# Two expert sublayers around attention: slots that add their rows to the residual in DRAM, and weights read as float32 in both

**Trace summary.** One profiled execution on the slowest core, in us unless ns is written; L12 is line 12 of the kernel. 1 busy time (PEld: TensorE's weight loads), 2 busy tenths in 40 slices (PEclk: granted clock), 3 DMA queues, 4 the chain that ended last, 5 costly groups with the idle time before them and its releaser, 6 DMA issues. The chain is left out here.

```text
span 4588.3 us, 58653 instructions; the slowest of 8 cores (4411.5 to 4588.3 us)
## 1 busy us (share of the span) xinstructions
PE 3340.2 (73%) x17648; PEld 1663.8 (36%) x17648; DVE 1326.7 (29%) x3315; ACT 932.2 (20%) x1899; POOL 1641.9 (36%) x1637
## 2 busy tenths in 40 slices
PE   2525867677956868588847777754699999999990
PEld 2412323333422334233413333334344444444440
DVE  2401212111211212122245777433122222222223
ACT  1200111111101111111124666422111111111110
POOL 1254545545354455456321000012433333333332
PEclk9987988898978989789979999865799999999995
DMA  5287498891989856800074000242545423543208
GB/s 177 91 190 204 75 252 170 209 276 38 199 191 261 157 184 132 212 17 22 10 229 134 10 10 6 70 147 104 212 177 177 175 94 112 175 179 114 88 22 297
DMA packets 282905, 642.60 MB, mean 140 GB/s; under 512 B 161264, under 2 KB 161520, under 8 KB 260080
## 3 DMA queue, kind: packets, MB, share of 16 engines
q0 software_dynamic: 226448, 474.57, 40.3%
q1 hardware_dynamic: 56160, 164.28, 10.1%
HBM read 1586.65 MB, written 513.28 MB: 458 GB/s over the span
## 5 line engine op out<-in xcount | busy, mean ns | idle before, releaser
L636 PE MATMUL pGU<-ring,xT 128*128 128x512 bf16 x7480 | 1834.4, 390 | 281.1 <-DMA ring<-wexp,widx 196.9
L636 PEld LDWEIGHTS pGU<-ring,xT 128*128 128x128 bf16 x7480 | 742.5, 100 | 1207.0 <-issue 393.8
L657 PE MATMUL pO<-ring,hidT 128*128 128x512 bf16 x3740 | 992.9, 389 | 0.0
L357 POOL DMA_INDIRECT ring<-wexp,widx x759 | 752.0, 991 | 655.9 <-PE pO L657 333.0
L561 DVE COPY hidT<-pHT 128x256 bf16<-128x256 bf16 x935 | 272.9, 292 | 2377.0 <-PE pHT L645 1796.6
L408 ACT ACTIVATE sg<-pGU 128x256 f32<-128x256 f32 x935 | 357.6, 384 | 2710.3 <-PE pGU L636 2206.3
L357 POOL DMA_INDIRECT ring<-wbf,widx x429 | 424.2, 989 | 800.2 <-PE pO L657 790.1
L645 PE MATMUL pHT<-idb_sb,hid 128*128 128x128 bf16 x1870 | 261.8, 223 | 308.2 <-DVE hid L566 259.2
L566 DVE TENSOR_TENSOR hid<-sg,pGU 128x256 bf16<-128x256 f32 x935 | 393.1, 420 | 273.2 <-ACT sg L408 168.5
L657 PEld LDWEIGHTS pO<-ring,hidT 128*128 128x128 bf16 x3740 | 333.3, 100 | 233.9 <-issue 22.2
L645 PEld LDWEIGHTS pHT<-idb_sb,hid 128*128 128x128 bf16 x1870 | 181.4, 99 | 547.9 <-issue 343.1
(11 more groups left out here) (151 smaller groups left out, 2038.2 us busy)
## 6 DMA issues: line engine op xcount, KB each, us to landing
yexp<-ot SPq DMA_DIRECT2D x85, 512.0 KB
xg<-xsort SPq DMA_DIRECT2D x85, 256.0 KB
xres<-ring SPq DMA_DIRECT2D x32, 512.0 KB, 2.9
ring<-wexp,widx POOLq DMA_INDIRECT x759
xsort<-zero SPq DMA_DIRECT2D x46, 256.0 KB, 4.2
ring<-xin SPq DMA_DIRECT2D x16, 512.0 KB, 4.0
xb_a<-xres SPq DMA_DIRECT2D x16, 512.0 KB
x<-xb_a SPq DMA_DIRECT2D x16, 512.0 KB
```

The lines of the kernel that those rows point to most:

```text
L357: e.indirect_dma_start(ring0[:, lo:lo + CW], None, wrows, bass.IndirectOffsetOnAxis(widx[:, j:j + 1], axis=0), bounds_check=bound, oob_is_ ...
L636: ins = e.matmul(pGU[m % 2][:], xT[s % NX][:, k * 128:(k + 1) * 128], weights(g, k), start=(k == 0), stop=(k == DC - 1))
L657: ins = e.matmul(pO[s2 % 2][:, n * 512:(n + 1) * 512], hidT[i % 3][:, c * 128:(c + 1) * 128], weights(g2, GE // 512 + 2 * c + n), start=(g ...
```

**Old kernel.**

- time, median of 3 runs: 4619.6 us (4583.86 to 4734.16)
- the profiled execution's own time: 4589.83 us
- span of the profiled core (slowest of 8): 4588.3 us
- spans of the 8 cores: 4411.5 to 4588.3 us
- TensorE (PE) busy: 3340.2 us, 73%
- VectorE (DVE), ScalarE (ACT), GpSimd (POOL) busy: 1326.7, 932.2, 1641.9 us
- gate/up matmuls, L636: 7480, 1834.4 us
- weight loads ring<-wexp, on GpSimd: 759, 752.0 us
- weight stores wbf<-ring, on GpSimd: 253, 248.5 us
- DMA moved by the core: 642.60 MB, mean 140 GB/s

**Task.**

```python
def ffn(x, norm_weight, router_weight, gate_up_weight, down_weight, alpha):   # E = 8 experts, HID = 2816
    normed = rmsnorm(x) * norm_weight
    probs = softmax(einsum('bsd,ed->bse', normed, router_weight))
    topk_w, topk_idx = top_k(probs, 2)
    topk_w = topk_w / topk_w.sum(-1, keepdims=True)
    combine = (one_hot(topk_idx, E) * topk_w[..., None]).sum(-2)
    moe_out = 0
    for e in range(E):
        gate, up = split(normed @ gate_up_weight[e].T)
        moe_out += combine[..., e, None] * ((silu(gate) * up) @ down_weight[e].T)
    return x + clip(alpha, -0.5, 2.0) * moe_out

x = x + 0.5 * ffn(layernorm(x), ...)
x = x + attention(layernorm(x), ...)      # 8 heads, causal, with a geometric bias
x = x + 0.5 * ffn(layernorm(x), ...)
```

**Change tried.** Both sublayers work with W = 2 and read the float32 weights; `wbf`, `xres`, `yexp`, the gathers and the final stage are gone. The residual is written straight to the sublayer's output, and each slot scales its rows by the gate as it leaves PSUM and adds them to that output by an indirect DMA with an add. To know token and gate of a sorted row, each row of `xsort` is 16 bytes longer (two gates, a position, a token), and these 16 bytes are read back for all slots before VectorE's slot loop. The filling of `xsort` moves from the prologue into the tile loads of the first sublayer; for the second the 16 bytes are filled again during the attention's norm. Stores of residual tiles stand two tiles behind the loads instead of one. Unit 0's weights, always expert 0, are loaded by plain DMAs, most of them before routing is done.

```diff
-                e.wait_ge(s_z, 1)
-                for s in range(NROW // 128):
-                    e.dma_start(xsort.ap()[s * 128:(s + 1) * 128, :], zero[:]).then_inc(s_zd, 16)
-                e.wait_ge(s_zd, 16 * (NROW // 128))
+                e.wait_ge(s_in, 16 * len(loads))
...
                 def f_sync(e):
-                    for t in range(QT):
...
-                        if t >= 1:
-                            e.wait_ge(s_xr, t)
-                            e.dma_start(xres.ap()[(t - 1) * 128:t * 128, :], xr[(t - 1) % 2]
-                                        ).then_inc(s_xrd[(t - 1) % 2], 16)
+                    for t in range(QT + 2):
+                        if t < QT:
+                            if t >= 3:
+                                e.wait_ge(s_xr, t - 2)
+                                e.wait_ge(s_y32, t - 2)
+                            e.dma_start(xt[t % 3], src.ap()[t * 128:(t + 1) * 128, :]).then_inc(s_xt[t % 3], 16)
+                            if idx == 1:
+                                for s in range(3 * t, min(3 * t + 3, NSLOT)):
+                                    e.dma_start(xsort.ap()[s * 128:(s + 1) * 128, :], none[:].bitcast(I32)).then_inc(s_zd, 16)
+                        if t >= 2:
+                            e.wait_ge(s_xr, t - 1)
+                            e.dma_start(dst.ap()[(t - 2) * 128:(t - 1) * 128, :], xr[t % 2]
+                                        ).then_inc(s_xrd[t % 2], 16)
...
+                    e.dma_start(xext[:].rearrange("p (s c) -> p s c", c=4),
+                                xsort.ap().rearrange("(s p) c -> p s c", p=128)[:, :, D // 2:XW // 2]).then_inc(s_xe, 16)
...
+                    def first_weights(g):
+                        for q in range(npart):
+                            lo = g * GT + q * CW
+                            e.dma_start(ring0[:, lo:lo + CW], wexp.ap()[0, g, :, q * CW:(q + 1) * CW]
+                                        ).then_inc(s_ld[g], 16)
+
+                    def add_slot(s):
+                        e.wait_ge(s_ova, s + 1)
+                        e.wait_ge(s_ovd, s + 1)
+                        if s >= W:
+                            for i in range(2):
+                                e.wait_ge(s_os[i], 16 * (s // W))
+                        e.indirect_dma_start(
+                            dst.ap(), bass.IndirectOffsetOnAxis(token[:, s:s + 1], axis=0),
+                            ot[s % 2][:], None, bounds_check=tbound, oob_is_err=False,
+                            compute_op=ALU.add).then_inc(s_os[s % 2], 16)
...
-                    for u in range(NU):
+                    for u in range(1, NU):
                         for g in range(NGRP):
-                            if u >= 1:
-                                e.wait_ge(s_dn, step_of(u * W - 1, g) + 1)
-                                if keep:
-                                    e.wait_ge(s_kp[g], 16 * u)
+                            e.wait_ge(s_dn, step_of(u * W - 1, g) + 1)
...
-                        if keep:
-                            for g in range(NGRP):
-                                e.wait_ge(s_ld[g], 16 * npart * (u + 1))
-                                e.indirect_dma_start(
-                                    krows, bass.IndirectOffsetOnAxis(kidx[:, u * NGRP + g:u * NGRP + g + 1], axis=0),
-                                    ring0[:, g * GT:(g + 1) * GT], None,
-                                    bounds_check=kbound, oob_is_err=False).then_inc(s_kp[g], 16)
+                            if g == 1 and u >= 2:
+                                for s in range((u - 2) * W, (u - 1) * W):
+                                    add_slot(s)
+                    for s in range((NU - 2) * W, NSLOT):
+                        add_slot(s)
...
-                            e.copy(ot[v % 2][:, 0:512], pO[v % 2][:, 0:512]).then_inc(s_ova, 1)
+                            e.mul(ot[v % 2][:, 0:512], pO[v % 2][:, 0:512], gate[:, v:v + 1]).then_inc(s_ova, 1)
...
+                    e.wait_ge(s_xe, 16)
+                    e.tensor_tensor(one(gate[:]), xe[:, :, 2:3], one(k_sb_[:, K_R:K_R + NSLOT]), ALU.is_equal)
...
-        ffn_sublayer(1, xin, wexp, 3, K_B1, 2, True)
+        ffn_sublayer(1, xin, x1)
         attn_sublayer()
-        ffn_sublayer(2, x2, wbf, 1, K_B2, 1, False)
-        final_sublayer()
+        ffn_sublayer(2, x2, yout)
```

More of the change, by code:

```diff
@@ L35 @@
 NO_ROW = 1 << 20
-K_W8, K_J1, K_S, K_J2, K_B1, K_B2 = 0, 8, 24, 64, 80, 80 + 3 * NGRP
-NCONST = K_B2 + NGRP
 def units(W):
     return 2 * T // (128 * W) + E - 1
-NROW = 128 * max(units(1), 2 * units(2))
+W = 2
+NU = units(W)
+NSLOT = NU * W
+NROW = 128 * NSLOT
+K_W8, K_J, K_S, K_B, K_TOK = 0, 8, 24, 64, 64 + 3 * NGRP
+K_R = K_TOK + QT
+NCONST = K_R + NSLOT
+XW = D + 8
 def build_program():
@@ L116, in build_program @@
         s_in = sem("s_in")
-        s_z = sem("s_z")
         s_zd = sem("s_zd")
-        with nc.sbuf_tensor("zero", [128, D], BF16) as zero, nc.Block("prologue") as blk:
+        with nc.Block("prologue") as blk:
             def pro_sync(e):
@@ L148, in build_program, with ffn_sublayer @@
         ffn_sems = {}
-        def ffn_sublayer(idx, src, wsrc, npart, kbase, W, keep):
-            NU = units(W)
-            NSLOT = NU * W
+        def ffn_sublayer(idx, src, dst):
             NX = 2 * W
             NPT = NGRP * W
-            kj = K_J1 if W == 1 else K_J2
+            npart = 3
             sbl = ExitStack()
@@ L184, in ffn_sublayer @@
             widx = mk("widx", [128, NU * NP], I32)
-            kidx = mk("kidx", [128, NU * NGRP], I32) if keep else None
-            krows = wbf.ap().rearrange("e g p c -> (e g p) c")
-            wrows = wsrc.ap().rearrange("e g p (q c) -> (e g p q) c", q=npart)
+            xext = mk("xext", [128, NSLOT * 4], I32)
+            token = mk("token", [128, NSLOT], I32)
+            gate = mk("gate", [128, NSLOT], F32)
+            wrows = wexp.ap().rearrange("e g p (q c) -> (e g p q) c", q=npart)
             CW = GT // npart
@@ L202, in ffn_sublayer @@
             nwb_sb = scratch(6, 8192, D, F32)
-            yn = [scratch(8 + (2048 * i) // 12288, (2048 * i) % 12288, D, BF16) for i in range(QT)]
+            yn_all = scratch(8, 0, QT * XW, BF16)
+            yn = [yn_all[:, i * XW:(i + 1) * XW] for i in range(QT)]
             TE = QT * E
@@ L242, in ffn_sublayer @@
             s_sc = sem(f"s_sc_{idx}")
+            s_ext = fsem("s_ext")
+            s_xe = fsem("s_xe")
+            s_gate = fsem("s_gate")
             s_ld = [sem(f"s_ld{g}_{idx}") for g in range(NGRP)]
             s_xg = [fsem(f"s_xg{i}") for i in range(NX)]
-            s_kp = [sem(f"s_kp{g}_{idx}") for g in range(NGRP)] if keep else None
             s_xtr = fsem("s_xtr")
@@ L255, in ffn_sublayer @@
             s_ovd = fsem("s_ovd")
-            s_os = [fsem(f"s_os{i}") for i in range(2)]
+            s_os = [sem(f"s_os{i}_{idx}") for i in range(2)]
             N = NSLOT * NGRP
@@ L302, in f_sync @@
                     e.wait_ge(s_sc, 32 * QT)
                     def rows_in(s):
-                        e.dma_start(xg[s % NX][:], xsort.ap()[s * 128:(s + 1) * 128, :]).then_inc(s_xg[s % NX], 16)
+                        e.dma_start(xg[s % NX][:].bitcast(I32), xsort.ap()[s * 128:(s + 1) * 128, 0:D // 2]).then_inc(s_xg[s % NX], 16)
                     for s in range(NX):
                         rows_in(s)
-                    for u in range(-1, NU + 1):
-                        if u >= 1:
[L310 to L318, removed]
@@ L319, in f_sync @@
-                    e.wait_ge(s_os[0], 16 * ((NSLOT + 1) // 2))
-                    e.wait_ge(s_os[1], 16 * (NSLOT // 2))
+                    e.dma_start(xext[:].rearrange("p (s c) -> p s c", c=4),
+                                xsort.ap().rearrange("(s p) c -> p s c", p=128)[:, :, D // 2:XW // 2]).then_inc(s_xe, 16)
+                    for s in range(NX, NSLOT):
+                        e.wait_ge(s_xtr, s - NX + 1)
+                        rows_in(s)
                     e.wait_ge(s_xrd[0], 16 * (QT // 2))
@@ L325, in f_gpsimd @@
                 def f_gpsimd(e):
+                    bound = e.alloc_register(f"bound_{idx}")
+                    tbound = e.alloc_register(f"tbound_{idx}")
+                    e.reg_mov(bound, E * NGRP * npart * 128 - 1)
+                    e.reg_mov(tbound, T - 1)
+                    def first_weights(g):
[13 more added lines that the diff above has]
+                            compute_op=ALU.add).then_inc(s_os[s % 2], 16)
+                    for g in range(4):
+                        first_weights(g)
                     e.wait_ge(s_nwb, 16)
@@ L328, in f_gpsimd @@
                         e.wait_ge(s_y32, t + 1)
-                        e.tensor_tensor(yn[t], y32[t % 2], nwb_sb, ALU.mult).then_inc(s_yn, 1)
+                        e.tensor_tensor(yn[t][:, 0:D], y32[t % 2], nwb_sb, ALU.mult).then_inc(s_yn, 1)
                     e.wait_ge(s_yn, QT)
-                    e.wait_ge(s_pos, 1)
```

(143 more changed lines are left out.)

28 lines of the change are left out of this document (9 added, 19 removed).

**Effect.** Change in run time: -9.3%.

The changed kernel took 4255.53 us (median of 4 runs, 4163.51 to 4335.89) against 4676.88 us (4 runs, 4583.86 to 4797.48). Over the two fast executions of each kernel (4173.31 against 4601.73 us) the ratio is 0.907, with a 95% interval of 0.889 to 0.925: about 9% faster. The two profiled executions took 4163.51 and 4589.83 us.

A forecast was written before the change was run, and what follows sets the result against it. The expert loops were taken to bound the kernel where the change acts; -410 (first loop) + 345 (second) - 45 - 75 - 40 - 55 = -280 us gave 4340 us, range 4180 to 4520.

The forecast's parts named there:

- the second loop: Second feed-forward loop: from 1255 to about 1600 us, +345, with seven more slots and float32 weights.
- the end: After the last slot: the combining of 89 us goes, less some 15 for the last two adds, -75 us.
- The reading of the slow slots: First loop: 37 us a slot against 30, from GpSimd issuing eleven stores a unit and loads waiting for them.
- The term: First feed-forward loop: from about 2010 to about 1600 us without the weight stores, -410 us.
- seven more slots: Second loop: seven slots added, 7 x 31 = 217 us.
- expert changes: Both loops: an expert's 100 us load against two units of 63 us, some 15 us each, 100 a loop.
- The pieces of 16 bytes: Start of each loop: VectorE awaits these pieces before its loop, which may cost 30 us more in each.
- the zeroing ahead of the first loads: Kernel start: about 45 of 60 us of zeroing removed.
- shorter waits for input tiles: Tile loads: part of the 79 us wait goes, about 30 us, and 25 in the second sublayer.
- two combine operations a tile: Attention's norm: these operations removed, about 40 us.
- The other side: Whole kernel: slower by over 2%, chance 0.09; by its strongest way the time ends near 4950 us.
- strongest rival: Both loops: float32 loads and adds into DRAM hold each expert change up by 60 us, 630 us more, near 4950.

**Why the prediction was right.**

The prediction gave 4340 us with a range of 4180 to 4520, and 0.78 for faster by over 2%; 4255.53 us came out. The direction and the place were right; terms of the sum and one reading were not. On cores 0 to 3 the change took 297 us off, beside the 280 of the prediction's sum, but that agreement is partly luck: the second loop cost 85 us less than forecast and the end won 25 more, while the start of the two sublayers won 93 less.

*Main cause: the weight stores of the first sublayer.* The kernel before without these stores alone took 1363 us for its first loop from the end of the first unit, against 1736 us with them and 1379 us in the changed kernel. So all of the 357 us that this loop won are theirs, and most of what its first unit won: from the first gate/up matmul on it is 1890 us before, 1475 without the stores alone and 1472 in the changed kernel. Put back into the changed kernel, they cost 405 us; with the same instructions but no bytes 228 us; with the bytes but spread among the next unit's loads 345 us; the eleven issues a unit alone, empty and waiting for nothing, 68 to 82 us. Three things add up: GpSimd does its work in order, so that it waits for a new expert's last load to land before it stores, and only then loads for the next unit; 44 indirect DMAs of about 1.29 us, 57 us in all, leave it little slack in a unit of 60 us to catch up; and 17.3 MB of stores stand in the queue ahead of loads that are awaited though they move nothing, for which TensorE waited up to 45.7 us in one piece on core 0.

*The reading of the slow slots failed.* The prediction took 37 us a slot with an idle DMA, against 30 us in the second loop, for GpSimd's issue of eleven stores a unit, and for loads that wait for these stores. That stretch came from the slowest core, on the die whose units took 72 to 81 us; on cores 0 to 3 the same units took 60 us with the stores in place. In the stretch itself (core 7, 2000 to 2100 us) TensorE waits for no load, while GpSimd waits 26.2 us for TensorE to free groups, so that GpSimd's issue is not what holds these slots up. What the stores cost on cores 0 to 3 sat in the seven units with a new expert, 109 to 128 us long where the changed kernel has 60 to 79; there the second half of the reading, loads that wait for stores, was right. The term came out near all the same, and by luck: it forecast 2010 to 1600 us, -410, for the first loop with its first unit, and cores 0 to 3 show 1890 to 1472 us, -418, so that both lengths were some 120 us too long. What lengthens the units on that other die stays open. Every profiled kernel with eleven more indirect DMAs a unit has such a die and the changed kernel's profile has none, so a part of the stores in it is not excluded. (The kernel before without the stores has units of 73 us on cores 4 to 7 too, but with TensorE busy 99% of the time at a granted clock of 0.81.)

*The second loop was mis-sized.* It was to grow by 345 us, 217 of them for seven more slots, 100 for expert changes. It grew by 260, from 1221 to 1481 us. Seven slots are 7 x 30.1 = 211 us (a slot is half of a 60.2 us unit), which leaves 49 us for all the rest, where 128 had been set. The expert changes were cheaper than thought: on core 0 of the changed kernel five units of the second loop take 70 or 71 us, all others 63 at most. An expert's 100 us of loading nearly fits into the two units in which it may run. The pieces of 16 bytes, forecast at up to 30 us a loop, cost nearly that: from the first gate/up matmul to VectorE's second product it is 30 us in both loops now, 6 or 7 before, so about 23 us.

*The gains at the start were given back.* 45 us for the zeroing ahead of the first loads and 55 for shorter waits for input tiles, 30 and 25 in the two sublayers, were forecast. The tiles' last statistics do begin 23 us earlier, but the first gate/up matmul starts at 279 us as it did at 280: on the slowest core the DMA engines are full from 220 to 280 us (busy share 1.02 to 1.06) and TensorE waits for scattered rows, 76.6 us in its longest wait. That unit 0's early weights hold the scatter up is the trace's suggestion; no run moved them. The 62 us at the end of the first unit are for the most part the stores' again: in the kernel before, TensorE of core 0 waits 41.2 us in one piece for the next unit's first load before this unit's last copy, and without the stores alone the unit ends at 397 us instead of 434 (372 in the changed kernel). At most 25 us are left to earlier tiles and early weights. In the second sublayer 24 us earlier tiles become 6 us.

*The end was worth more.* Without the combining after the last slot 75 us were to go, measured were 100 (112 to 12). The attention's norm without its two combine operations a tile was to give 40 us and gave 32.

*The other side did not come.* In the strongest rival, adds into DRAM and float32 loads hold each expert change up by 60 us; units with a new expert take 60 to 79 us in the first loop of the changed kernel, and TensorE's longest wait for a load is 6.0 us on its slowest core.

**What to carry to other kernels.**

An engine or a queue that works in order turns each wait into a wait of everything behind it: here a store that waits for a load to land held up the next loads (228 us though no byte moved), and an empty load behind a burst of stores was awaited for 42 us. Keeping a cast copy of the weights for later saved half of the second loop's reading, but writing it cost 373 us of the first loop, while the second grew by 260, 211 of them for more slots, once units of two slots hid the float32 loads. Before a rate is read from a stretch, look whether other cores show the same rate there: the slowest core's profile had a second loss on top of the first.

**What the runs showed of the hardware.**

- An indirect DMA whose rows are all out of bounds took GpSimd as long as one that moves data: the stores took 982 ns as a mean where a new expert's moved their bytes, and 982 where none did; the empty ones read from a constant tile took 991, and loads 991 to 997, each with about 0.3 us behind it. Skipping by index saved the transfer, not the issue.
- An empty indirect DMA can be slow to land: the first load behind a burst of 17.3 MB of stores moved nothing and landed 42.3 us after its issue, about 1 us before the last of the stores.
